# Eighteen gathered tiles moved into the first stage of a graph layer, and the loads of x onto another queue

### Which function is being tuned?

```python
xn = _layernorm(x, axis=-1)
# _L0_gnn_ref(xn, edge_index, edge_attr_64, W, b, gamma, beta):
msgs = jnp.concatenate([node_features[source], edge_features], axis=-1)
msgs = jax.nn.silu(msgs @ W + b)
out = jax.ops.segment_sum(msgs, target, num_segments=node_features.shape[0])
# layer norm of out, * gamma + beta
x = x + _L0_gnn_ref(...) + _L0_mix_ref(xn[None], Wqkv, Wout, bout)[0]
x = x + _L0_ffn_ref(_layernorm(x, axis=-1)[None], ...)[0]
```

### Which lines change?

Of 18 later chunks (50, 53, ... 101) the last of the four tiles is no longer gathered from `y_dram` within the loop. Its raw rows of x are gathered into SBUF in the first stage, ahead of the 20 raw tiles, and wait there. In the loop VectorE takes their statistics (chunks 6 to 23), ScalarE scales them, TensorE turns them and multiplies them into the same PSUM bank as the edge products, and ScalarE writes the bias where the gathered rows would have been. Room for them comes from `node_work` and from a new `late_space`, in which buffers that are used only later now overlay them; `gamma_rows` is therefore loaded later. The loads of x, of `dst_i`, `base_i` and `base_row_i` move from GpSimd's queue to SyncE's, ahead of the stores of y; `src_i` is loaded first on GpSimd's.

```diff
+KEPT = 18
+KEPT_FIRST = 50
+LATE_TILES = 9
+KEPT_CHUNKS = [KEPT_FIRST + QUADS * i for i in range(KEPT)]
...
             def gathers_of(n):
...
+                if kept_at(n) is not None:
+                    return GROUPS - 1
                 return GROUPS if n < NC - QUADS else LAST_GROUPS
...
                 def _(sp):
...
+                    def load_x(i):
+                        lo, hi = X_LOADS[i]
+                        if i >= X_AHEAD:
+                            sp.wait_ge(x_landed[i % X_AHEAD], 16 * (i // X_AHEAD))
+                        sp.dma_start(x_all[:, lo:hi, :], x_tiles[:, lo:hi, :]).then_inc(x_landed[i % X_AHEAD], 16)
+
                     sp.dma_start(w_node[:, :, :], w_gnn[0:D, :].rearrange("(k p) n -> p k n", p=P)).then_inc(first_landed, 16)
+                    load_x(0)
                     sp.dma_start(b_rows[:, :], b_gnn.to_broadcast([P, D])).then_inc(first_landed, 16)
+                    for i in range(1, len(X_LOADS)):
+                        load_x(i)
+                    sp.dma_start(dst_i[:, :], dst).then_inc(edges_landed, 16)
+                    sp.dma_start(base_i[:, :], base_group.to_broadcast([P, NS * GROUPS])).then_inc(edges_landed, 16)
...
                     for m in range(STORES):
                         store_y(m)
...
                 def _(pool):
...
+                    def gather_kept(i):
+                        column = KEPT_CHUNKS[i] * GROUPS + GROUPS - 1
+                        pool.indirect_dma_start(
+                            kept_row(i), None, x,
+                            bass.IndirectOffsetOnAxis(ap=src_i[:, column:column + 1], axis=0)).then_inc(kept_landed, 16)
...
-                    load_x(0)
-                    load_x(1)
+                    pool.dma_start(src_i[:, :], src).then_inc(src_landed, 16)
...
                     pool.wait_ge(src_landed, 16)
+                    for i in range(KEPT):
+                        gather_kept(i)
                     for r in range(RAW):
                         gather_raw(r)
...
                 def _(pe):
...
-                                                w_edge[rows, :], start=True, stop=True)
+                                                w_edge[rows, :], start=True, stop=not last_kept)
+                        if kept_at(n) is not None:
+                            i = kept_at(n)
+                            pe.wait_ge(kept_copied, W_KEPT + i + 1)
+                            for h in range(KC):
+                                ins = pe.matmul(banks[:, 1, (PAIR - 1) * D:PAIR * D], kept_t[:, i % 2, h * P:(h + 1) * P], w_kept[:, h, :],
+                                                start=False, stop=(h == KC - 1))
                         ins.then_inc(edge_summed, 1)
+
+                    def turn_kept(i):
+                        pe.wait_ge(kept_rooted_scaled, 1 + i + 1)
+                        if i >= 1:
+                            pe.wait_ge(kept_copied, W_KEPT + i)
+                        for h in range(KC):
+                            ins = pe.transpose(banks[:, 6, h * P:(h + 1) * P], kept_row(i)[:, h * P:(h + 1) * P], ident[:, :])
+                        ins.then_inc(kept_turned, 1)
...
                 def _(dve):
...
+                        if 0 <= n - KEPT_STATS < KEPT:
+                            i = n - KEPT_STATS
+                            if i == 0:
+                                dve.wait_ge(kept_landed, 16 * KEPT)
+                            dve.bn_stats(kept_stats[:, i, :], kept_row(i)).then_inc(kept_moments_made, 1)
...
                 def _(act):
...
+                    act.wait_ge(w_centred, 1)
+                    act.copy(w_kept[:, :, :], w_node[:, :, :]).then_inc(kept_copied, 1)
+                    act.copy(b_kept[:, 0, :], b_rows).then_inc(kept_copied, 1)
+
                     for n in range(NC):
                         silu(n)
+                        if kept_at(n + 5) is not None:
+                            i = kept_at(n + 5)
+                            act.wait_ge(kept_moments_made, KEPT + 2)
+                            act.activation(kept_row(i), kept_row(i), ACT.Identity, scale=kept_rstd[:, i:i + 1]).then_inc(kept_rooted_scaled, 1)
+                        if kept_at(n + 2) is not None:
+                            i, m = kept_at(n + 2), n + 2
+                            act.wait_ge(segments_summed, m + 1 - RING_CHUNKS)
+                            act.wait_ge(kept_copied, W_KEPT)
+                            act.copy(msg[:, m % RING_CHUNKS, GROUPS - 1, :], b_kept[:, 0, :])
+                            act.wait_ge(kept_turned, i + 1)
+                            if i >= 2:
+                                act.wait_ge(edge_summed, KEPT_CHUNKS[i - 2] + 1)
+                            act.copy(kept_t[:, i % 2, :], banks[:, 6, 0:D]).then_inc(kept_copied, 1)
```

More of the change, by code:

```diff
@@ L41 @@
 assert X_LOADS[-1][1] == NT
+X_AHEAD = 2
 STORE = 4
@@ L64 @@
 A_TILES = NT + RAW
+KEPT = 18
+KEPT_FIRST = 50
+LATE_TILES = 9
+KEPT_CHUNKS = [KEPT_FIRST + QUADS * i for i in range(KEPT)]
+XT_RING = 4
 RAW_LOADS = [(t, min(t + RAW_GROUP, A_TILES)) for t in range(NT, A_TILES, RAW_GROUP)]
@@ L182, in program, with in_late @@
         empty_row = sb("empty_row", [P, ROW])
+        LATE = LATE_TILES * D + 7 * EXPERTS
+        late_space = sb("late_space", [P, LATE])
+        late_taken = 0
+        def in_late(shape, lanes=P):
+            nonlocal late_taken
+            begin, late_taken = late_taken, late_taken + int(np.prod(shape))
+            assert late_taken <= LATE
+            names = "abc"[:len(shape)]
+            flat = late_space[0:lanes, begin:late_taken]
+            return flat if len(shape) == 1 else flat.rearrange(
+                f"p ({' '.join(names)}) -> p {' '.join(names)}", **dict(zip(names[1:], shape[1:])))
         tick = sem("tick")
@@ L202, in program @@
         y_stored = [sem(f"y_stored{part}") for part in range(Y_PARTS)]
-        N_CONSTS = 7
+        N_CONSTS = 6
         wkv_landed = sem("wkv_landed")
@@ L212, in program @@
         x_all = node_rows[:, :, 0:D]
-        x_landed = [sem(f"x_landed{h}") for h in range(2)]
+        x_landed = [sem(f"x_landed{h}") for h in range(X_AHEAD)]
         measured = sem("measured")
@@ L233, in program @@
             x_rows = node_work[:, C_LAST:2 * C_LAST, :]
-            w_mix = sb("w_mix", [P, KC, D])
+            w_mix = in_late([KC, D])
             stats = sb("c_stats", [P, C_LAST, 6])
@@ L239, in program @@
             xf_t = node_work[:, 3 * C_LAST:4 * C_LAST, :]
-            choice = sb("choice", [P, C_LAST, EXPERTS])
+            choice = in_late([C_LAST, EXPERTS])
             best = sb("best", [P, C_LAST])
             counted = sb("counted", [P, EXPERTS], F32R)
-            batch_count = sb("batch_count", [P, EXPERTS])
+            batch_count = in_late([EXPERTS])
             tri = sb("tri_count", [P, P], F32R)
             ones = sb("ones_count", [P, P], F32R)
-            bias = sb("bias", [P, D])
-            ranks = sb("ranks", [P, C_LAST, EXPERTS])
-            work = sb("slot_work", [P, C_LAST, EXPERTS])
+            bias = in_late([D])
+            ranks = in_late([C_LAST, EXPERTS])
+            work = in_late([C_LAST, EXPERTS])
             slot_f = sb("slot_f", [P, C_LAST])
-            offsets = sb("offsets", [P, 3, EXPERTS])
+            offsets = in_late([3, EXPERTS])
             after = sb("after", [EXPERTS, 1])
@@ L265, in program @@
             grown = sb("offset_grown", [EXPERTS, 1])
[L266 to L269, removed]
+            spread = in_late([3, EXPERTS], lanes=EXPERTS)
+            before_e = in_late([P], lanes=EXPERTS)
+            upto_e = in_late([P], lanes=EXPERTS)
+            lane_rows = in_late([P], lanes=EXPERTS)
             clean = sb("clean", [P, 1])
-            page_iota = sb("page_iota", [P, SLOT_TILES])
+            page_iota = in_late([SLOT_TILES])
             owner_work = sb("owner_work", [P, SLOT_TILES])
@@ L277, in program @@
         onehot = sb("onehot", [P, NT, EXPERTS], F32R)
-        reversed_iota = sb("reversed_iota", [P, EXPERTS])
+        reversed_iota = in_late([EXPERTS])
         slot_i = sb("slot_i", [P, NT], I32)
-        owner = sb("owner", [P, SLOT_TILES])
-        b2_rows = sb("b2_rows", [P, D])
-        b1_rows = sb("b1_rows", [EXPERTS, HID])
+        owner = in_late([SLOT_TILES])
+        b2_rows = in_late([D])
+        b1_rows = in_late([HID], lanes=EXPERTS)
+        gamma_rows = in_late([D])
         class Semaphores:
@@ L510, in c_centre @@
             dve.wait_ge(S.aggregated, k * 2 + 1)
+            if not later(k):
+                dve.wait_ge(consts_landed, 16 * (N_CONSTS + 1))
             for j in range(m):
@@ L695, in program, with kept_row, kept_at @@
             ring = msg.rearrange("p c g d -> p (c g d)")
-            Y_RING, XT_RING, Y_BANKS = 20, 16, 4
+            Y_RING, Y_BANKS = 20, 4
+            late_tiles = late_space[:, 0:LATE_TILES * D].rearrange("p (t d) -> p t d", d=D)
+            xt_ring = late_tiles[:, 0:XT_RING, :]
```

(83 more changed lines are left out.)

10 lines of the change are left out of this document (removed).

### Where does the old version spend its time?

One profiled execution on the slowest core, in us unless ns is written; L12 is line 12 of the kernel. 1 busy time (PEld: TensorE's weight loads), 2 busy tenths in 40 slices (PEclk: granted clock), 3 DMA queues, 4 the chain that ended last, 5 costly groups with the idle time before them and its releaser, 6 DMA issues.

```text
span 1270.0 us, 20078 instructions
## 1 busy us (share of the span) xinstructions
PE 1031.5 (81%) x6623; PEld 602.9 (47%) x6623; DVE 838.2 (66%) x2072; ACT 678.5 (53%) x893; POOL 928.8 (73%) x976
## 2 busy tenths in 40 slices
PE   8988999988888888886666777788788888873873
PEld 7864444444444444443333444455455555553542
DVE  6776666555555555564466677888888888884662
ACT  2346888777767766673224444445444444410772
POOL 4567777777777777777777777777777777774675
PEclk9997999999999999997877888878877777765997
DMA  8987666555666666544645555555555555568561
GB/s 285 327 301 195 173 193 179 160 165 162 167 168 176 170 173 166 164 133 129 158 123 155 153 154 154 154 155 165 154 154 155 157 161 152 147 197 247 167 200 51
DMA packets 140198, 218.99 MB, mean 172 GB/s; under 512 B 23189, under 2 KB 108125, under 8 KB 140096
## 3 DMA queue, kind: packets, MB, share of 16 engines
q0 software_dynamic: 47344, 129.40, 35.0%
q1 hardware_dynamic: 92752, 88.32, 25.2%
HBM read 181.19 MB, written 38.41 MB: 173 GB/s over the span
## 4 chain that ended last, share of the span: by engine, by line
POOL 35%; PE 29%; DVE 15%; issue 15%; DMA 5%; DVEq 0%; ACT 0%; ACTq 0%; POOLq 0%; SPq 0%
POOL msg L1196 33%; PE banks L1270 7%; PE banks L1307 5%; PE banks L1361 4%; DVE msg L1497 4%; DMA msg<-y_dram,src_i 4%; PE banks L1284 4%; PE banks L1293 3%; POOL out L880 1%; PE banks L1350 1%; DMA out<-msg,node 1%; DVE c_stats L486 1%; DVE node_work L531 1%; DVE node_rows L537 1%; DVE node_work L549 1%
## 5 line engine op out<-in xcount | busy, mean ns | idle before, releaser
L1196 POOL DMA_INDIRECT msg<-y_dram,src_i x811 | 783.3, 966 | 260.9 <-issue 239.8
L1497 DVE TENSOR_TENSOR msg<-msg,banks 128x1024 f32<-128x1024 f32 x210 | 256.1, 1220 | 268.2 <-DMA msg<-y_dram,src_i 215.2
L1270 PE MATMUL banks<-w_edge,attr_sb 64*128 64x256 f32 x1680 | 286.1, 466 | 172.0 <-DVE msg L1497 171.8
L1822 ACT ACTIVATE msg<-msg 128x1024 f32<-128x1024 f32 x210 | 222.0, 1057 | 362.4 <-DVE msg L1497 360.9
L1270 PEld LDWEIGHTS banks<-w_edge,attr_sb 64*128 64x128 f32 x1680 | 172.8, 217 | 267.0 <-DVE msg L1497 133.8
L1307 PE MATMUL banks<-node_rows 128*128 128x512 f32 x392 | 193.7, 617 | 0.0
L1284 PE MATMUL banks<-msg,mask 128*32 128x256 f32 x1680 | 158.7, 455 | 0.0
L1307 PEld LDWEIGHTS banks<-node_rows 128*128 128x128 f32 x392 | 70.6, 193 | 77.7 <-issue 66.3
L1822 ACT ACT_TABLE_LOAD x79 | 101.4, 1283 | 1.4
L1293 PE MATMUL banks<-window,place_mask 128*128 128x256 f32 x280 | 92.6, 460 | 0.0
L880 POOL DMA_INDIRECT out<-msg,node x64 | 63.4, 990 | 32.6 <-issue 17.1
(11 more groups left out here) (216 smaller groups left out, 1321.0 us busy)
## 6 DMA issues: line engine op xcount, KB each, us to landing
attr_sb<-in_attr SPq DMA_DIRECT2D x140, 192.0 KB
msg<-y_dram,src_i POOLq DMA_INDIRECT x811
sorted_in<-empty_row SPq DMA_DIRECT2D x16, 650.0 KB
msg<-sorted_in SPq DMA_DIRECT2D x16, 520.0 KB, 4.0
node_rows<-xt_dram SPq DMA_DIRECT2D x49, 128.0 KB
y_dram<-msg SPq DMA_DIRECT2D x12, 512.0 KB, 5.5
xt_dram<-acc SPq DMA_DIRECT2D x12, 512.0 KB, 8.5
node_work<-xt_dram SPq DMA_DIRECT2D x15, 384.0 KB, 3.4
```

Source lines behind the costliest of these rows:

```text
L1196: pool.indirect_dma_start(msg[:, c, g, :], None, y_dram, bass.IndirectOffsetOnAxis(ap=src_i[:, n * GROUPS + g:n * GROUPS + g + 1], axis=0) ...
L1270: ins = pe.matmul(banks[:, a, g * D:(g + 1) * D], attr_sb[rows, s % 2, k, g, :], w_edge[rows, :], start=True, stop=True)
L1497: dve.tensor_tensor(m, m, banks[:, 0:2, :], ALU.add).then_inc(msg_added, 1)
L1822: act.activation(msg[:, c, :, :], msg[:, c, :, :], ACT.Silu).then_inc(silu_done, 1)
```

### How fast was the old version?

| | before |
|---|---|
| median of 3 runs, us | 1275.65 (1274.45 to 1275.65) |
| profiled execution, span us | 1270.0 |
| PE / DVE / ACT / POOL busy, share of the span | 81% / 66% / 53% / 73% |
| chain that ended last, by engine | POOL 35%, PE 29%, DVE 15%, issue 15%, DMA 5% |
| share of the chain on the loop's gathers (L1196) | 33% |
| DMA, mean | 172 GB/s, 218.99 MB |

### What was expected?

The prediction took GpSimd's gathers, about 1.27 us each, to bound the edge loop. Its sum was 1275.65 - 22.9 (18 gathers) + 4 (late start) + 1.5 (TensorE lag, statistics) = 1258.3 us; it predicted 1259 us, range 1252 to 1269 us.

### Did it help?

The kernel now needs 1.6% less time.

| | before | after |
|---|---|---|
| median, us | 1275.65 (1274.45 to 1276.07, 4 runs) | 1255.46 (1251.62 to 1258.22, 4 runs) |
| ratio, 95% interval | | 0.9842 (0.9825 to 0.986) |
| profiled execution, span us | 1270.0 | 1250.1 |
| first loop gather, us | 68.53 | 71.75 |
| last loop gather, us | 1097.73 | 1079.18 |

The changed kernel is 1.6% faster. The page after, in the parts that answer to those of before: busy shares, the span in 40 slices, and the costliest groups (busy us, mean ns of one | idle before, releaser). The first group answers to the earlier trace rows.

What follows compares the result with a forecast made beforehand.

Steps and rivals of the forecast that it cites:

- reason for the gain: Edge loop: GpSimd sets the pace at about 1.27 us a gather; 18 gathers removed from it save 22.9 us.
- two costs: 4 us for a delayed start of the edge loop, and 1.5 us for TensorE's lag and the statistics on VectorE.
- 18 x 1.27 = 22.9 us: Edge loop: 18 gathers removed, each 0.966 us plus 0.30 us of issue on GpSimd.
- The issue of the 18 gathers is hidden in the first stage: First stage: GpSimd's 14 us idle before its first loop gather, and some between x loads, hide nearly all issue time.
- Four microseconds for a late start of the loop: First stage: DMA engines full from 15 to 60 us, 2.4 MB more, y stores behind x loads; 4 us delay.
- the predicted cause: First stage: full DMA engines with 2.4 MB of kept tiles, and y stores behind all x loads, delay the loop 4 us.
- TensorE is filled up, and the ring absorbs it: Chunks 50 to 101: TensorE takes 14.4 to 15.1 us per three chunks against 14.0 of gathers; ten-chunk ring absorbs the lag.
- The 1.5 us taken for it: Edge loop: cost of TensorE's lag from kept tiles and of their statistics on VectorE, 1.5 us.
- at most 1.9 us: Edge loop: TensorE's added two turns and two multiplications for a chunk with a kept tile, 4 x 0.47 us.
- route to a slower time: First stage: late y stores fill the ring of 20 y tiles, TensorE stops, loop 25 us later, 1278 us; slower 0.06.

### Why was the prediction right?

It forecast 1259 us, and the time is 1255.5 us. Its reason for the gain holds. Of its two costs, one had another cause than it said, and of the other nothing was found.

**The main cause is that the loop has 18 gathers fewer, and that GpSimd's issue of gathers sets its pace.** The prediction took 18 x 1.27 = 22.9 us. In the traces the stretch from first to last loop gather shrank from 1029.2 to 1007.4 us, by 21.8 us, while one gather kept its 0.97 us and its 0.30 us of issue. DMA engines and TensorE are ruled out as what sets the pace: from 400 to 600 us the DMA share stayed at 0.57, and TensorE took on 17.1 us more work there while GpSimd's busy time didn't change (151.9 and 151.7 us). With ten kept tiles instead of 18 the kernel took 1267.3 us, with none but the same moved loads 1277.2 us, and that stretch 1018.1 and 1031.3 us. So it isn't the move of the loads that brings the gain: alone it made the kernel 0.23% slower. The Trainium skill, "DMA: Bandwidth & Descriptors", section "Issuing engines are not separate DMA queues", says that DMAs from all issuing engines end up on the same 16 DMA engines, and that issuing from several engines only saves the time it takes an engine to issue. The runs agree: alone the moved loads made the kernel 2.8 us slower, and they helped only where GpSimd's time for issuing was short, as the next step shows.

**The issue of the 18 gathers is hidden in the first stage: right, and it needed the moved loads.** The prediction counted on GpSimd's 14 us of idle time and some more between its loads. With the loads left on GpSimd's queue the gathers ran without a pause up to the loop, which began at 76.97 us instead of 71.75 us, and the kernel took 1259.3 us. So without the moved loads the 18 gathers cost 8.4 us of the loop's start (76.97 against 68.53 us). With them they cost nothing: the moved loads without a kept tile began the loop at 72.19 us, with the 18 gathers it began at 71.75 us.

**Four microseconds for a late start of the loop: near in size (3.2 us), wrong in cause.** The prediction named full DMA engines, with 2.4 MB of kept tiles, and stores of y that stand behind all loads of x. But the loads alone, without a kept tile, began the loop at 72.19 us, 3.7 us late, so the 2.4 MB weren't needed. What held the changed kernel up is a small load: the bias rows, needed by TensorE's first multiplication of this stage, were issued behind the first tiles of x and beside the list of source rows, took 7.6 us to land instead of 3.5 us, and the first products started 3.8 us late. TensorE then worked without a gap, 54.5 us from its first product to the last store of y as before, so that store went out 3.8 us late (68.0 against 64.2 us); the gather came 0.6 us sooner behind it, which leaves the 3.2 us. The stores behind all loads of x cost TensorE nothing here. That 4 us was so near is luck.

Taking this delay away uncovers others of the same size. With the bias rows loaded first, the loop began only 1.1 us earlier (70.68 us): the predicted cause came up, VectorE stood 4.5 us before the full ring of y tiles and TensorE lost 1.9 us. With the stores placed between the loads as well, that wait was gone, but the first products came 2.2 us late and slowly, and the loop began at 72.72 us. What an order of loads without any of these delays would bring was not measured.

**TensorE is filled up, and the ring absorbs it: right. The 1.5 us taken for it: nothing of it was found, though so small a cost can't be ruled out.** TensorE was busy for 248.7 of the 250 us from 300 to 550 us, against 215.0 us before, and GpSimd still waited no longer for free slots (4.4 us in the whole loop, 7.0 us before; 4.0 to 11.6 us in all the runs). With all work on the kept tiles left out the kernel took 1255.1 us against 1255.5 us, with 5.5 to 6.6 us between the fastest and the slowest run of either. A kept tile's cost to TensorE was overestimated as well: at most 1.9 us was taken from adding up the matmuls' durations, which overlap. The work left out took away 16.0 us of TensorE's busy time in that stretch, and 23.3 us in the whole kernel (1024.2 against 1047.5 us), so 0.9 to 1.3 us for each of 18 tiles.

**The sum with measured terms:** 21.8 us less from first to last loop gather, 3.2 us of later start, 1.4 us less behind the last gather give 20.0 us (19.9 us by the spans, 20.2 us by the medians). The prediction had 22.9 - 1.5 = 21.4 us for the first of these, 4 us for the second and nothing for the third, 17.4 us in all. Whether the missing 1.1 us of the 22.9 us are a cost of the kept tiles or the scatter between runs can't be told.

The prediction's route to a slower time, a full ring of y tiles that delays the loop by 25 us, exists, but is small: it took 4.5 us of VectorE's and 1.9 us of TensorE's time once the bias rows came early, and 1.2 us of VectorE's in the changed kernel.

From the last loop gather to the end it took 170.9 to 175.0 us in eight profiled executions of eight kernels that do nearly the same from there on. Differences of 2 or 3 us between two of their times can't be read as an effect in the loop. The first and the last loop gather are the better measure: the first came at 71.61 to 72.19 us in the four kernels that share the order of the first loads, and the last at 1079.18 and 1080.64 us with and without the work on the kept tiles.

### What carries over to other kernels?

Where an engine issues without a pause for 80% of the span, the time of a change is the number of its instructions times their pace, plus the shift of the first one; look up the times of the first and the last of them before anything else. Work moved off that engine may fill others to the brim, if a deep buffer stands between them and they have slack later on. When loads are moved to another queue, look at the smallest load that something waits for at the start, and how late it lands. Then measure what moving it brings, as the next delay may stand right behind it: here putting it first began the loop 1.1 us earlier, and the kernel's time didn't fall.

### What did the runs show of the hardware?

The same loads (x, `dst_i`, `base_i`, `base_row_i`) went out in smaller packets from SyncE's queue than from GpSimd's. The queues before, then after (packets, MB, share of 16 engines):

```profile
q0 software_dynamic: 47344, 129.40, 35.0%
q1 hardware_dynamic: 92752, 88.32, 25.2%
```

```profile
q0 software_dynamic: 45392, 122.36, 33.4%
q1 hardware_dynamic: 99632, 95.35, 27.5%
```

About 7.0 MB changed queues: 1952 packets fewer on q0, 3.6 KB each, and 6880 more on q1, 1.0 KB each. The loads of 896 KB of x landed in 7.7 us in the median on either queue in these two kernels, and in 8.4 us on SyncE's with the moved loads alone.

On GpSimd a gather of 128 rows of 1 KB shows 0.97 us of busy time, and its rows land some 5 us after its issue (5.0 us in the median for the raw tiles before, 5.5 us after). The Trainium skill, "Perfetto Trace Analysis", section "DMA Instruction — SWDGE (GPSIMD)", says that the end of such an instruction in the profile is the end of its descriptors' making and not of the transfer; the two durations agree with that.
